# Weight quantization moved from GpSimd to VectorE and ScalarE, with another pacing

**Profile.** How to read it: one execution, slowest core, us unless ns; L and a number is a source line. 1 busy time by engine, 2 the same in 40 slices (tenths; PEclk the granted TensorE clock), 3 DMA queues, 4 the chain that set the end, 5 groups by cost and what they waited for, 6 DMA issues and landing times.

```text
span 2797.3 us, 20261 instructions; the slowest of 8 cores (2782.2 to 2797.3 us)
## 1 busy us (share of the span) xinstructions
PE 1482.2 (53%) x5546; PEld 576.8 (21%) x5609; DVE 369.2 (13%) x1360; ACT 542.1 (19%) x1187; POOL 625.0 (22%) x393
## 2 busy tenths in 40 slices
PE   1223453554222221323123249989829889888996
PEld 0111111111010000001001013333214334333342
DVE  2445333433010100000000000000000110100100
ACT  0001122221101110212121126555401102011020
POOL 1000000001565555645555550000000000000000
PEclk9666555566555655555555557777759979899798
DMA  3222333422323232332322320000061221322213
GB/s 85 56 59 75 95 110 111 130 75 70 78 67 77 65 79 71 69 67 64 71 61 64 71 57 8 1 1 1 2 177 52 76 91 46 103 72 78 80 46 117
DMA packets 184269, 194.21 MB, mean 69 GB/s; under 512 B 114142, under 2 KB 152288, under 8 KB 183136
## 3 DMA queue, kind: packets, MB, share of 16 engines
q10 hardware_dynamic: 42624, 97.14, 11.6%
q1 hardware_dynamic: 126240, 51.40, 7.9%
q0 software_dynamic: 15296, 44.38, 6.0%
HBM read 139.26 MB, written 29.49 MB: 60 GB/s over the span
## 4 chain that ended last, share of the span: by engine, by line
PE 38%; DMA 22%; POOL 17%; issue 10%; DVE 7%; ACT 4%; ACTq 1%; DVEq 0%; POOLq 0%; SPq 0%
DMA wtout<-wqbf 9%; POOL qsc L494 8%; PE psim L1082 8%; POOL wqbf L498 6%; PE pwork L839 6%; PE psim L1106 4%; PE pwork L1106 4%; PE pav L873 3%; DMA wstage<-W 3%; PE psim L790 3%; ACT attnT L802 3%; POOL qsc L490 2%; PE psim L997 2%; DMA ktok<-kvT_sb 2%; DMA xbufB<-x 2%
## 5 line engine op out<-in xcount | busy, mean ns | idle before, releaser
L790 PE MATMUL psim<-qhatT,khsT 64*128 64x512 bf16 (+3 forms) x515 | 198.5, 420 | 666.8 <-ACT attnT L802 657.3
L802 ACT ACTIVATE attnT<-psim,negC 128x512 bf16<-128x512 f32 (+3 forms) x515 | 287.7, 654 | 920.2 <-POOL wqbf L498 628.3
L1082 PE MATMUL psim<-xnTg,W1B 128*128 128x512 bf16 x1003 | 238.7, 379 | 18.0 <-ACT h1full L1097 16.9
L494 POOL TENSOR_SCALAR qsc<-qsc 128x1024 f32<-128x1024 f32 x64 | 233.9, 3654 | 10.6 <-POOL qsc L490 10.6
L839 PE MATMUL pwork<-attnT,dind 128*2 128x512 bf16 (+3 forms) x640 | 216.6, 514 | 0.0
L790 PEld LDWEIGHTS psim<-qhatT,khsT 64*128 64x128 bf16 x515 | 48.3, 98 | 775.4 <-issue 749.1
L1097 ACT ACTIVATE h1full<-psim,b_sb 128x512 bf16<-128x512 f32 x128 | 86.7, 687 | 625.9 <-PE psim L1082 556.0
L885 DVE CAST outunT<-pav 128x512 bf16<-128x512 f32 x32 | 22.1, 692 | 1241.1 <-PE pav L879 1241.1
L498 POOL TENSOR_SCALAR wqbf<-qsc 128x1024 bf16<-128x1024 f32 x64 | 177.5, 2773 | 9.9 <-POOL qsc L494 9.9
L857 POOL DMA_DIRECT2D dinvt<-pairden x32 | 16.8, 526 | 724.3 <-ACT pairden L854 644.7
L1140 POOL DMA_DIRECT2D y<-y_sb x16 | 8.8, 547 | 736.4 <-DVE y_sb L1132 736.4
(11 more groups left out here) (141 smaller groups left out, 1273.5 us busy)
## 6 DMA issues: line engine op xcount, KB each, us to landing
wstage<-W ACTq DMA_DIRECT2D x128, 512.0 KB, 3.9
w2ring<-w2qt SPq DMA_DIRECT2D x32, 512.0 KB, 3.6
w2ring<-w2qt ACTq DMA_DIRECT2D x32, 512.0 KB, 3.4
xbufA<-x POOLq DMA_DIRECT2D x16, 512.0 KB, 4.9
w1qt<-wtout POOLq DMA_DIRECT2D x32, 256.0 KB, 3.3
w2qt<-wtout POOLq DMA_DIRECT2D x32, 256.0 KB, 3.3
xbufB<-x POOLq DMA_DIRECT2D x32, 256.0 KB, 3.5
wstage<-Wq ACTq DMA_DIRECT2D x8, 512.0 KB, 4.3
```

The source lines that it names most:

```text
L494: t2 = prog.add("gpsimd", lambda g: g.tensor_scalar(qsc[:, 0:wdt], qsc[:, 0:wdt], MAGIC, 1.0, ALU.subtract, ALU.min), [t1])
L790: cc=cc, po=po, diag=diag: tt.matmul(ring_ap2(slot, 0, 128, 0, w), khsT[po:po + 64, c * 128:(c + 1) * 128], qhatT[po:po + 64, bp, cc, j0 * ...
L802: ts_=ts_: s.activation(attnT[:, ts_, c, j0 * 128:j0 * 128 + w], ring_ap2(slot, 0, 128, 0, w), AF.Exp, bias=negC[:, 0:1]),
L1082: sp=sp: tt.matmul(PM1[rot][:, 0:TW], W1B[:, c, fc * 128:(fc + 1) * 128], xnTg[:, sp, c, :], start=(c == 0), stop=(c == ND - 1)),
```

**Timings so far.**

| | before |
|---|---|
| time, median of 2 runs | 2813.74 us (2812.25 to 2815.23) |
| the profiled execution | 2798.88 us, span of the slowest core 2797.3 us |
| all cores | 2782.2 to 2797.3 us, mean granted TensorE clock 0.69 |
| busy: PE / DVE / ACT / POOL | 1482.2 / 369.2 / 542.1 / 625.0 us |
| POOL busy, 700 to 1700 us | 545.97 us |
| first head ends, pass 2 starts, last head ends | about 290, 689, 2015 us |

**Task.**

```python
def _quantize(W):
    gamma = jnp.mean(jnp.abs(W))
    return jnp.clip(jnp.round(W / (gamma + EPS)), -1.0, 1.0)
Wq1 = _quantize(W1)          # 4096 x 1024
Wq2 = _quantize(W2)          # 1024 x 4096
h = jax.nn.relu(jnp.einsum('bsd,fd->bsf', x, Wq1) + b1)
out = jnp.einsum('bsf,df->bsd', h, Wq2) + b2
```

**Modification.** The three GpSimd instructions of a tile in pass 2 become VectorE (scale, add `MAGIC`), ScalarE (subtract `MAGIC`, written back to the staging buffer) and VectorE (clip to -1..1, written as bf16). The scratch tile `qsc` is free after the second instead of after the third. The units are handed out one per head while preparation steps are left, and four per head afterwards.

```diff
--- before.py
+++ after.py
@@ -487,18 +487,17 @@
             else:
                 dd, q = divmod(idx, NQ2)
                 wdt, gc = PW, 1
-            t1 = prog.add("gpsimd", lambda g: g.tensor_scalar(
+            t1 = prog.add("vector", lambda v: v.tensor_scalar(
                 qsc[:, 0:wdt], wstage[:, slot, 0:wdt], ginv[:, gc:gc + 1],
                 MAGIC, ALU.mult, ALU.add), [st["ld"], qstate["g1"],
                                             qstate["qsc_free"]])
-            t2 = prog.add("gpsimd", lambda g: g.tensor_scalar(
-                qsc[:, 0:wdt], qsc[:, 0:wdt], MAGIC, 1.0,
-                ALU.subtract, ALU.min), [t1])
-
-            t3 = prog.add("gpsimd", lambda g: g.tensor_scalar(
-                wqbf[:, 0, 0:wdt], qsc[:, 0:wdt], -1.0, None,
-                ALU.max), [t2, qstate["wqbf_free"]])
-            qstate["qsc_free"] = t3
+            t2 = prog.add("scalar", lambda s: s.add(
+                wstage[:, slot, 0:wdt], qsc[:, 0:wdt], magc[:, 0:1]),
+                [t1, t_mag])
+            qstate["qsc_free"] = t2
+            t3 = prog.add("vector", lambda v: v.tensor_scalar(
+                wqbf[:, 0, 0:wdt], wstage[:, slot, 0:wdt], 1.0, -1.0,
+                ALU.min, ALU.max), [t2, qstate["wqbf_free"]])
             qstate["wst"][slot] = t3
             nsub = wdt // 128
             tdt = prog.dma("sync", lambda y, nsub=nsub, wdt=wdt: y.dma_start_transpose(
@@ -911,7 +910,7 @@
                 if si < len(steps_next):
                     steps_next[si]()
                     si += 1
-            run_quant(qper)
+            run_quant(1 if si < len(steps_next) else qper + 1)
         emit_den(prev_hd)
         blk_tail[B4] = emit_av(prev_hd)
         while si < len(steps_next):
```

**Estimate beforehand.** The prediction took pass 2 over the weight tiles, not attention, as the bound from 689 to 1661 us. Attention would end at about 1740 us instead of 2015, second half unchanged: saving some 275 us, giving 2540 us, range 2430 to 2670.

**Outcome.** New time over old: 0.8575, so faster.

The change took the kernel from 2812.25 us (median of 10 runs, 2802.88 to 2840.01) to 2413.48 us (11 runs, 2400.18 to 2426.95): ratio 0.8575, 95% interval 0.8549 to 0.8601.

A forecast was written before the change was run, and what follows sets the result against it.

The forecast's parts named there:

- what would bound a tile: Pass 2, each tile: the transpose, 5.0 us, then its store, 3.3 us, plus about 1 us of wakeup, 9.5 us.
- wakeup: Pass 2, each tile: about 1 us on top of transpose and store, within the 9.5 us.
- the first two blocks and pass 1: Before pass 2: load stalls mostly go, two blocks end near 770 us, then four heads finish pass 1 in about 70.
- 12 heads take 480, five take 220: Heads that carry pass 2: 40 us each with 12 key tiles, 44 with 16, about 700 us for 17 heads.
- The count: Pass 2: four tiles in each of 17 heads, 68 in all, holding ScalarE about 28 us a head.
- Exponentials that "no longer hide": Pass 2, heads with 12 key tiles: 28 us of tiles plus 12 of own work on ScalarE, 40 us a head.
- The last block: Pass 2, heads with 16 key tiles: 28 us of tiles plus 16 of own work on ScalarE, 44 us a head.
- the last 11 heads: Attention after pass 2: the 11 heads left take 200 us at the old kernel's 18 us, ending near 1740 us.
- 22 heads of 48 us, 1060 us: Old kernel's pass 2: three tiles a head and partly hidden exponentials, 48 us a head, about 1060 us for 22 heads.
- transpose 5.0 us plus store 3.3: Pass 2, each tile: times taken from the old kernel's DMA rows for the two transfers in series.
- The way to a slower end: Pass 2: tiles cost ScalarE the full 14.6 us each, unhidden; 17 heads take about 1210 us, time 3050; slower 0.03.

**Why the time fell, and why by more than was predicted.**

**The main cause.** A quantized tile stopped being a chain of arithmetic, transpose and store issue in one engine's queue. Before, GpSimd did 7.5 us of arithmetic on a tile, then had to issue the store of its transposed copy; its queue stood still for the 5.4 to 5.7 us until the transpose landed, and only then came the next tile's arithmetic: 14.6 us a tile. After, the arithmetic runs on VectorE and ScalarE beside the store, and inside a head a tile takes mostly 8.4 to 8.7 us, the store and the transpose alone. Over 64 tiles, with the heads between them, the step fell from 15.6 to 9.5 us, or 389 us over 63 steps (pass 2 starts 144 us later under the new pacing, with 14 more heads done, and 139 us fewer are left behind it). With the engines moved and the old pacing kept, the kernel took 2445.05 us (0.8736 of the kernel before, which took 2800.33 us beside it); with the new pacing alone it took 2790.35 us (0.9959).

The chain of the changed kernel that ended last (start us, us, what) shows the two links and no arithmetic:

```profile
1003.38 3.09 DMA wtout<-wqbf
...
1007.06 3.24 DMA w1qt<-wtout
1010.42 3.06 DMA wtout<-wqbf
...
1014.07 4.60 DMA w1qt<-wtout
1018.79 3.05 DMA wtout<-wqbf
1021.94 0.48 issue
1022.42 4.52 DMA w1qt<-wtout
```

**What in the move did it.** The speed of the engines was the lesser part. The kernel before with one word changed, the store issued from SyncE's queue, took 2489.74 us (0.8883) with every arithmetic instruction left on GpSimd: 8.3 us a tile. The Trainium skill, "Perfetto Trace Analysis", section "Tensor Engine Instruction (MATMUL, LD_WEIGHTS)", says of the execution queues of ScalarE, VectorE and GpSimd, unlike TensorE's, that they are strict FIFO, first in, first out. The trace of before agrees: the tile's first instruction starts at 1014.25 us, 0.05 us after the store's issue, which had waited 5.38 us for the transpose.

**Right: what would bound a tile.** The prediction said that the transpose and then its store would set the tile, since there is one buffer between them. With two such buffers the changed kernel fell to 2351.61 us (0.8391), and stores left the chain. The size was near too: 9.5 us were forecast (its parts, 5.0 and 3.3 us and about 1 us of wakeup, add up to 9.3) and 8.35 us measured. No row stood behind the wakeup; in the chain above it is 0.7 us (0.6 before a store, 0.1 before a transpose).

**Nearly right: the first two blocks and pass 1.** Two blocks were forecast to end near 770 us; ScalarE began the third at 747.2. The four heads that finish pass 1 took 67 us where 70 were forecast.

**Wrong: "12 heads take 480, five take 220".** This is the step that failed: the time of the 17 heads that carry pass 2. They took from 814.1 to 1429.9 us by the starts of their exponentials, 616 us instead of 700, and those 84 us are the larger part of the 110 that the profiled spans fell further than forecast (385 us, forecast 275). Three terms of it were too large:

- The count, 43 us. The prediction gave four tiles to each of 17 heads, 68 in all; there are 64. The first head had three and took 36.8 us instead of 40, and the last had one, 19.9 us instead of 44. The head before the last had four, but the fourth has no later load behind it, so ScalarE was free after its subtraction: 28.1 us instead of 44.
- Exponentials that "no longer hide", 27 us. In the third block (12 key tiles) the other eleven heads took 37.5 us on average, where 28 us of tiles and 12 of own work, 40 us, were forecast. ScalarE's own work on a head is about 7.2 us there and, every second head, about 15.7 with the wait for the row sums. Heads with the short one took 34.3 us on average, and three of the six 32.6 to 33.4, no more than four tiles of the bare chain (4 x 8.35 us): their exponentials hide wholly. Heads with the long one took 41.5 us.
- The last block (16 key tiles), 14 us. Its other three heads took 39.4 us on average, where 44 were forecast. Four tiles hold ScalarE, whose next exponentials stand behind their subtractions and load issues, for 25.5 us instead of 28 (1274.5 to 1299.9 us, first subtraction to the last load's issue): two of the steps take 8.7 us instead of 9.5, and the first only 6.0, since the transpose before it has no store to wait for. The own work, 16 us in the sum, is 9.5 to 10.7 us and every second head 20.0.

How a short head hides, in ScalarE's timeline of the changed kernel (own work from 998.89 to 1006.10 us, the next head from 1031.46):

```profile
998.89 0.69 ACT L801 ACTIVATE attnT<-pwork,negC 128x512 bf16<-128x512 f32 x1 [7.09 <-DVE wqbf L498]
...
1006.10 1.13 ACT L494 ACTIVATE wstage<-qsc,magc 128x1024 f32<-128x1024 f32 x1
...
1031.46 2.42 ACT L801 ACTIVATE attnT<-psim,negC 128x512 bf16<-128x512 f32 x4 [6.93 <-DVE wqbf L498]
```

Under that own work the last tile's transpose (1003.38 us) and the store of the tile before it (998.11 us, 5.15 us) run on, and the chain above does not pause. Heads included, a tile took 9.5 us, one more than the bare chain of store and transpose.

Of the other 26 us, 23 are the first two blocks, which ended earlier than forecast; the remaining 3 are small terms that nearly cancel (the last 11 heads took 207 us where 200 were forecast). One figure of the prediction does not fit the trace but carries nothing: 22 heads of 48 us, 1060 us, for the old pass, which took 984 us from its first tile to its last.

**Wrong in its parts, nearly right in its sum: transpose 5.0 us plus store 3.3.** Measured are medians of 3.1 and 4.8 to 5.0 us. That the sum came out near was luck, as the two changed places. The load of a later tile starts when the arithmetic of a tile is done. Before, that is when the transpose starts; after, when the store starts. The one that starts together with the load is the slow one. In the changed kernel itself, the transpose of a head's first tile, which starts with a load (1049.38 and 1049.34 us), took 5.30 us. A store that started 1.5 us ahead of a load (1007.06 and 1008.58 us) took only 3.24 us, and a transpose 1.8 us behind that load (1010.42 us) 3.06. The last tiles of the pass have no load left, and there the difference is gone: before, the last two transposes took 3.0 us (4.9 in the median of the 62 others), and in the changed kernel the last three stores took 3.2 us (4.9 in the median of the 61 others).

**The way to a slower end did not come.** It had the old 14.6 us a tile on ScalarE. That needed the arithmetic to stay in series with the transpose, which the dependences of the changed kernel don't ask: the scale of the next tile only needs the scratch buffer, free after the subtraction.

**What to carry to other kernels.**

When a queue both computes and issues the transfers that follow from its results, look at what its next computation stands behind: a wait of a transfer in front of it puts the two in series, and moving the issue to another queue can bring most of what a faster engine would (here 0.8883 against 0.8736 of the time before). Then find the next pair in series (here one buffer between transpose and store), and when work is spread over a list, count its items to the end before multiplying. A pacing rule is worth little as long as the item's own chain is the limit.

**What the runs showed of the hardware.**

- Three GpSimd instructions on the same 128x1024 tile took 1.13 us (multiply by a column, add a constant; f32 to f32), 3.65 us (subtract, minimum, in place) and 2.77 us (maximum, to bf16). VectorE took 0.76 us for the first and 0.71 us for minimum and maximum together, to bf16. The Trainium skill, "GPSIMD Engine Reference", section "Engine selection", has GpSimd at roughly line rate for operations of one input; the first takes 1.5 times VectorE's time, which may pass for that; the other two take four to five times as long as VectorE's instructions, so that here the measurement decides. Which of operation, place and type costs it was not tried.
- A 512 KB load that starts with it lengthens the 128x1024 transpose from 3.0 us to 4.9 to 5.3 us and a 256 KB store issued by GpSimd from 3.2 to 4.9 us. With two buffers for the transposed tile, so that load, store and transpose run at once, the median transpose took 5.7 us and the stores 5.8 to 6.0 us, and the kernel was still faster (2351.61 us).
